# Stating the last semaphore wait first, and implied waits once, in a decoder layer on eight cores

**Profiler page.** One profiled execution on the slowest core, in us unless ns is written; L12 is line 12 of the kernel. 1 busy time (PEld: TensorE's weight loads), 2 busy tenths in 40 slices (PEclk: granted clock), 3 DMA queues, 4 the chain that ended last, 5 costly groups with the idle time before them and its releaser, 6 DMA issues. The chain is left out here.

```text
span 146.4 us, 3508 instructions; the slowest of 8 cores (141.7 to 146.4 us)
## 1 busy us (share of the span) xinstructions
PE 117.4 (80%) x1302; PEld 84.2 (57%) x1302; DVE 116.1 (79%) x278; ACT 84.4 (58%) x159; POOL 66.6 (45%) x106
## 2 busy tenths in 40 slices
PE   5679899794769999999998798866898767768750
PEld 5557788443515383576757585643766646656530
DVE  1256999999668686583899887889968999999980
ACT  3347021105762994618486944365487899896562
POOL 8120089997000234805627874143525447540382
PEclk9969999999999999999999999999689999999997
DMA  3899999991000000000000000000000000000013
GB/s 96 196 286 243 186 200 336 370 284 35 4 0 0 4 0 2 0 4 0 4 4 2 0 0 7 0 0 4 0 0 4 0 0 2 2 4 0 0 36 108
DMA packets 11328, 8.88 MB, mean 61 GB/s; under 512 B 1328, under 2 KB 11056, under 8 KB 11312
## 3 DMA queue, kind: packets, MB, share of 16 engines
q1 hardware_dynamic: 10624, 8.28, 20.6%
q10 hardware_dynamic: 688, 0.39, 1.0%
HBM read 8.14 MB, written 0.52 MB: 59 GB/s over the span
## 5 line engine op out<-in xcount | busy, mean ns | idle before, releaser
L1098 DVE SCALAR_TENSOR_TENSOR stage<-bank,conv_sb,stage 128x127 f32<-128x127 f32 x64 | 17.4, 340 | 0.1
L536 POOL TENSOR_TENSOR oT_l<-o,oT_h 128x512 f16<-128x512 f32 x8 | 9.2, 1158 | 17.1 <-ACT oT_h L625 17.0
L1373 PE MATMUL bank<-xt_h,w_h 128*128 128x256 f16 x40 | 11.5, 287 | 3.1 <-DVE xt_l L927 2.3
L683 ACT ACTIVATE probT<-bank 128x512 f32<-128x512 f32 x16 | 8.6, 602 | 8.5 <-PE bank L1470 8.5
L971 DVE TRANSPOSE_TENSOR_REDUCE tmax<-bank 128x16 f32<-128x512 f32 x16 | 10.0, 683 | 4.1 <-PE bank L1453 2.8
L744 ACT ACTIVATE stage<-bank,conv_sb 128x128 f32<-128x128 f32 x32 | 11.8, 461 | 1.8 <-PE bank L1373 1.8
L385 POOL TENSOR_TENSOR qT<-qT,prob2T 128x512 f32<-128x512 f32 x6 | 7.5, 1274 | 10.0 <-DVE prob2T L961 9.9
L1024 DVE TENSOR_TENSOR bank<-bank,maskT 128x512 f32<-128x512 f32 x16 | 10.3, 691 | 2.0 <-PE bank L1573 1.8
L1373 PE MATMUL bank<-xt_l,w_h 128*128 128x256 f16 x40 | 11.5, 288 | 0.0
L1373 PE MATMUL bank<-xt_h,w_l 128*128 128x256 f16 x40 | 11.5, 287 | 0.0
L452 POOL TENSOR_TENSOR ve<-mv,eps_ln 128x1 f32<-128x1 f32 x12 | 2.3, 190 | 20.3 <-DVE mv L1010 12.3
(11 more groups left out here) (169 smaller groups left out, 336.7 us busy)
## 6 DMA issues: line engine op xcount, KB each, us to landing
stage<-in_w_t SPq DMA_DIRECT2D x2, 1024.0 KB, 9.4
stage<-in_w_qkv SPq DMA_DIRECT2D x8, 128.0 KB, 5.9
prob2T<-in_w_o SPq DMA_DIRECT2D x1, 1024.0 KB, 11.2
stage<-in_w_qkv SPq DMA_DIRECT2D x2, 256.0 KB, 4.0
ct_in<-in_ctx_t SPq DMA_DIRECT2D x2, 256.0 KB, 5.8
x_in<-in_x SPq DMA_DIRECT2D x1, 512.0 KB, 7.8
out<-x_in SPq DMA_DIRECT2D x4, 128.0 KB, 1.7
xt_in<-in_x_t ACTq DMA_DIRECT2D x2, 128.0 KB, 4.9
```

The costliest lines, as they stand in the source:

```text
L536: pool.tensor_tensor(oT_l[:, b % 2, 4 * p:4 * (p + 1), :].rearrange("p c s -> p (c s)"), o[:, b % 2, 4 * p * S:4 * (p + 1) * S], oT_h[:, b ...
L683: act.activation(probT[:, b % 2, g, :, :].rearrange("p i s -> p (i s)"), bank[A_S[b][g]][:, :], ACT.Exp).then_inc(a_exp, 1)
L1098: last = dve.scalar_tensor_tensor(y[c][:, k, :, dst], src[:, m, :, frm], conv_sb[:, k, tap:tap + 1], y[c][:, k, :, dst], ALU.mult, ALU.add)
L1373: last = mm(out_, lhsT, rhs, start=(k == 0), stop=(k == n - 1))
```

**Starting point.**

| what | value |
|---|---|
| time, median of 3 runs | 148.71 us (148.11 to 158.86) |
| the profiled execution: its time is the span of its slowest core, core 4 | 146.4 us |
| spans of the 8 cores in it | 141.7 to 146.4 us |
| TensorE matmul busy | 117.4 us (80%), 1302 instructions |
| VectorE busy | 116.1 us (79%), 278 instructions |
| ScalarE busy | 84.4 us (58%), 159 instructions |
| GpSimd busy | 66.6 us (45%), 106 instructions |
| mean granted TensorE clock of core 4 | 0.971 |

**Computes.**

```python
# x: (32, 128, 256); context: (32, 128, 256); mask: (32, 1, 128, 128)
x = _layernorm(x + attn(x, Wq, Wkv, Wo, bo))                      # 16 heads of 64, 4 key heads, rotary
x = _layernorm(x + xattn(x, ctx, ctx, mask, Wq, bq, ..., Wo, bo)) # 16 heads of 16
x = _layernorm(x + ffn(x, w1, conv_w, conv_b, w2))                # 256 -> 1024 -> 256
# ffn: bit_linear(silu(conv3(bit_linear(x, w1))), w2), where
# bit_linear rounds x to 8 bits by token and w to -1, 0, 1 by its mean
```

**Modification.** In some forty calls, the wait that ends last in the trace is moved to the first place, and a wait that an earlier call of the same engine has already made sure of is stated only in the first call that needs it. The instructions, their order, their tiles and the banks stay as they are. The core of the diff (the other calls are of the same two kinds):

```diff
@@ c_token_dq, GpSimd
                 pool.wait_ge(c_clip, c + 1)
-                pool.wait_ge(w_mean, 1)
+                if c == 0:
+                    pool.wait_ge(w_mean, 1)
@@ a_exps, ScalarE
-                act.wait_ge(a_shifted, b + 1)
-                wait_from(act, a_weighed, 2 * (b - 1))
-                wait_from(act, a_summed, b - 1)
+                if g == 0:
+                    act.wait_ge(a_shifted, b + 1)
+                    wait_from(act, a_weighed, 2 * (b - 1))
+                    wait_from(act, a_summed, b - 1)
@@ c_centre, ScalarE
-                act.wait_ge(l_conv, 16)
                 act.wait_ge(c_up, nth(c, i))
                 if c >= BACK:
                     act.wait_ge(c_hturned, nth(c - BACK, i))
+                if c == 0 and i == 0:
+                    act.wait_ge(l_conv, 16)
@@ c_left_tap, VectorE
-                dve.wait_ge(l_conv, 16)
                 dve.wait_ge(c_mid, nth(c, i))
@@ a_scores, TensorE
-                for done, value in last_of(ROT_DONE, [(n, half) for n in range(3 if b < 2 else 6) for half in range(2)]):
-                    pe.wait_ge(done, value)
+                if b % 2 == 0:
+                    for done, value in last_of(ROT_DONE, [(n, half) for n in range(3 if b < 2 else 6) for half in range(2)]):
+                        pe.wait_ge(done, value)
@@ b_scores, TensorE
-                pe.wait_ge(b_k, 2 * KC)
                 pe.wait_ge(b_q, b + 1)
+                if b == 0:
+                    pe.wait_ge(b_k, 2 * KC)
@@ c_project_up, TensorE
-                pe.wait_ge(w_q, 1)
-                pe.wait_ge(c_xl, c + 1)
+                if i == 0:
+                    pe.wait_ge(c_xl, c + 1)
+                if c == 0 and i == 0:
+                    pe.wait_ge(w_q, 1)
@@ c_project_down, TensorE
-                pe.wait_ge(w_q, 2)
                 pe.wait_ge(c_hq, nth(c, PARTS[c] - 1))
+                if c == 0:
+                    pe.wait_ge(w_q, 2)
```

More of the change, by code:

```diff
@@ L444, in a_xbias @@
             def a_xbias(b):
-                pool.wait_ge(l_x, 16)
-                pool.wait_ge(l_bo, 16)
+                if b == 0:
+                    pool.wait_ge(l_x, 16)
+                    pool.wait_ge(l_bo, 16)
                 pool.tensor_tensor(x_in[:, b, :], x_in[:, b, :], bo_t[:, :], ALU.add).then_inc(a_xb, 1)
@@ L466, in x1_bias @@
             def x1_bias(b):
-                pool.wait_ge(l_xbias, 64)
                 pool.wait_ge(a_x1, b + 1)
+                if b == 0:
+                    pool.wait_ge(l_xbias, 64)
                 pool.tensor_tensor(x_in[:, b, :], x1[:, b, :], xbo_t[:, :], ALU.add).then_inc(a_x1b, 1)
@@ L664, in ternary_round @@
             def ternary_round(j):
-                act.wait_ge(k_magic, 2)
-                act.wait_ge(w_scaled, 1)
+                if j == 0:
+                    act.wait_ge(w_scaled, 1)
+                    act.wait_ge(k_magic, 2)
                 act.activation(stage_w[j], stage_w[j], ACT.Identity, scale=wscale[:, j:j + 1], bias=magic[:, 0:1]).then_inc(w_rounded, 1)
@@ L679, in a_exps @@
             def a_exps(b, g):
-                act.wait_ge(a_shifted, b + 1)
-                wait_from(act, a_weighed, 2 * (b - 1))
-                wait_from(act, a_summed, b - 1)
+                if g == 0:
+                    act.wait_ge(a_shifted, b + 1)
+                    wait_from(act, a_weighed, 2 * (b - 1))
+                    wait_from(act, a_summed, b - 1)
                 act.activation(probT[:, b % 2, g, :, :].rearrange("p i s -> p (i s)"), bank[A_S[b][g]][:, :], ACT.Exp).then_inc(a_exp, 1)
             def a_spreads(b, p):
-                act.wait_ge(a_spread, b + 1)
+                if p == 0:
+                    act.wait_ge(a_spread, b + 1)
                 wait_from(act, a_oT, count(2, b - 2, p))
-                if b == 1:
+                if b == 1 and p == 0:
                     for done, value in last_of(ROT_DONE, ((3, 0), (3, 1))):
@@ L698, in b_keys @@
             def b_keys(c, e):
-                act.wait_ge(k_keys, 2)
-                act.wait_ge(b_kproj, c + 1)
+                if e == 0:
+                    act.wait_ge(b_kproj, c + 1)
+                if c == 0 and e == 0:
+                    act.wait_ge(k_keys, 2)
                 act.activation(k2T[:, c, e, :], bank[B_K[c]][:, :], ACT.Identity, scale=kscale[:, e:e + 1],
@@ L704, in b_queries @@
             def b_queries(b):
-                act.wait_ge(l_xbias, 64)
                 act.wait_ge(b_qproj, b + 1)
                 wait_from(act, b_scored, b - 1)
+                if b == 0:
+                    act.wait_ge(l_xbias, 64)
                 for c in range(KC):
@@ L712, in b_exps @@
             def b_exps(b, j):
[L713 to L719, removed]
+                if j == 0:
+                    act.wait_ge(b_shifted, b + 1)
+                    wait_from(act, b_weighed, b - 1)
+                    if b == 0:
+                        act.wait_ge(wo_lo, 1)
+                    if b == 1:
+                        for done, value in last_of(ROT_DONE, ROT_DONE):
+                            act.wait_ge(done, value)
                 act.activation(prob2T[:, b % 2, j, :, :].rearrange("p i s -> p (i s)"), bank[B_S[b][j]][:, :], ACT.Exp).then_inc(b_exp, 1)
@@ L952, in a_rope @@
                 turned = [turned_at(n, half) for half in range(2)]
-                dve.wait_ge(t_copied, 1)
+                dve.wait_ge(a_proj, projected(n, 0))
+                if n == 0:
+                    dve.wait_ge(t_copied, 1)
                 if n > 2:
@@ L956, in a_rope @@
                         dve.wait_ge(done, value)
-                dve.wait_ge(a_proj, projected(n, 0))
                 dve.tensor_tensor(to[0], near, cosine, ALU.mult)
@@ L967, in a_col_max @@
             def a_col_max(b, g):
-                dve.wait_ge(k_max, 2)
                 dve.wait_ge(a_scored, count(G, b, g))
+                if b == 0 and g == 0:
+                    dve.wait_ge(k_max, 2)
                 wait_from(dve, a_mturned, b - 1)
@@ L980, in a_own_blocks @@
             def a_own_blocks(b):
-                dve.wait_ge(k_mask, 1)
                 dve.wait_ge(a_nmax, b + 1)
+                if b == 0:
+                    dve.wait_ge(k_mask, 1)
                 wait_from(dve, a_shifted, b - 1)
@@ L1012, in b_values @@
             def b_values(z):
-                dve.wait_ge(l_xbias, 64)
-                dve.wait_ge(k_v, 1)
                 dve.wait_ge(b_vproj, z + 1)
+                if z == 0:
+                    dve.wait_ge(l_xbias, 64)
+                    dve.wait_ge(k_v, 1)
                 dve.scalar_tensor_tensor(v2[:, 2 * z:2 * z + 2, :, 0, :], bank[B_V[z]][:, :].rearrange("p (b n d) -> p b n d", b=2, n=XH),
@@ L1020, in b_mask_scores @@
             def b_mask_scores(b, j):
-                dve.wait_ge(m_copied, 1)
-                dve.wait_ge(b_scored, b + 1)
+                if j == 0:
+                    dve.wait_ge(b_scored, b + 1)
+                if b == 0 and j == 0:
+                    dve.wait_ge(m_copied, 1)
                 at = bank[B_S[b][j]][:, :].rearrange("p (i s) -> p i s", i=4)
@@ L1410, in a_project_k @@
             def a_project_k(z, *free):
-                pe.wait_ge(w_lo, 1)
                 pe.wait_ge(a_xl, KC * (z + 1))
+                if z == 0:
+                    pe.wait_ge(w_lo, 1)
                 take(free)
@@ L1424, in a_project_q @@
                 z, y = q // 2, q % 2
-                pe.wait_ge(w_lo, 2 * y + 3)
-                pe.wait_ge(a_xl, KC * (z + 1))
+                if z == 0 and half == 0:
+                    pe.wait_ge(w_lo, 2 * y + 3)
+                if y == 0 and half == 0:
+                    pe.wait_ge(a_xl, KC * (z + 1))
                 take(free)
@@ L1435, in a_project_v @@
             def a_project_v(z, *free):
-                pe.wait_ge(w_lo, NPIECE)
+                if z == 0:
+                    pe.wait_ge(w_lo, NPIECE)
                 pe.wait_ge(a_xl, KC * (z + 1))
@@ L1476, in a_weigh @@
                 pe.wait_ge(a_exp, count(4, b, 2 * p + 1))
-                pe.wait_ge(a_v, b // 2 + 1)
+                if p == 0:
+                    pe.wait_ge(a_v, b // 2 + 1)
                 take(free)
@@ L1485, in a_sums @@
             def a_sums(b, *free):
-                pe.wait_ge(k_sum, 2)
                 pe.wait_ge(a_exp, 4 * b + 4)
+                if b == 0:
+                    pe.wait_ge(k_sum, 2)
                 take(free)
@@ L1496, in a_spread_inverse @@
             def a_spread_inverse(b, *free):
-                pe.wait_ge(k_head, 1)
                 pe.wait_ge(a_inv, b + 1)
+                if b == 0:
+                    pe.wait_ge(k_head, 1)
                 take(free)
@@ L1508, in a_project_out @@
             def a_project_out(b, p, *free):
-                pe.wait_ge(wo_lo, 1)
                 pe.wait_ge(a_oT, count(2, b, p))
+                if b == 0 and p == 0:
+                    pe.wait_ge(wo_lo, 1)
                 take(free)
@@ L1525, in b_project_k @@
```

(11 more changed lines are left out.)

**Forecast.** It took TensorE, running without pause in attention, and behind 98 us a chain of waits hopping between engines as bounds. Savings of 0.3 to 0.6 us there and up to 0.5 before, off 148.7, gave 147.9 us, between 146.2 and 149.0.

**Effect.** The edit saved 1.1% of the run time.

The changed kernel took 147.62 us against 148.47 us, medians of 20 executions each; the ratio is 0.9889 with a 95% interval of 0.9847 to 0.993, so it is faster by about 1.1%.

What follows compares the result with a forecast made beforehand.

Steps and rivals of the forecast that it cites:

- a sum of 0.4 to 1.1 us: Whole kernel: 0.3 to 0.6 us on the late chain plus up to 0.5 us before 98 us, off 148.7 us.
- The reading of which wait rides: GpSimd call at line 508: the first-stated wait rides on the instruction; the second shows up alone at 121.31 us, ahead.
- The price of a place: Calls whose late wait stands second: they start 0.14 us after their releaser instead of 0.04, so 0.10 us a place.
- The place it was priced on: Scores of batch 3: late wait read as standing second, start 0.14 us after their releaser.
- six places on the late chain: Scores, two up projections, two left taps, one centre tap: 0.05 to 0.10 us each, 0.3 to 0.6 us together.
- How the sum was split: Behind 98 us 0.3 to 0.6 us; before it up to 0.5 us at perhaps five places where TensorE really waits.
- the self-attention part, where calls follow without a pause: TensorE in the attention part: stand-alone waits have passed before the engine reaches them, so removing or turning them is worth nothing.
- The slower way, an additional low granted clock: TensorE idles longer between calls, the clock falls in one more stretch: about 2 us more, 150.5 us; over 2% slower 0.05.

**Why the prediction was right, and where a step missed.**

The forecast was 147.9 us, a little faster and well within 2%, from a sum of 0.4 to 1.1 us; measured were 147.62 us against 148.47. Its own terms add up to 0.3 to 1.1 us. That the two medians lie 0.85 us apart, near the middle of the sum, is partly luck, since both contain executions of more than 157 us. The firmer number is a core's span, the mean over cores with a mean granted clock above 0.95: 143.96 us before and 143.14 after, 0.82 us less.

**The main cause.** In a call with several waits, the one stated first rides on the instruction and the others stand alone in front of it. Where the wait that ends last stands alone and its engine is held up by it, the instruction starts about 0.1 us late. The change puts that wait first. Turning the order alone, with every wait kept, shortened the stretch from the first self-attention shift to the last down projection from 97.36 to 96.65 us, which is all that the whole change does there. Dropping 40 implied waits that already stood behind, 27 wait instructions, left it at 97.34 to 97.36. Adding one passed wait to each of 48 TensorE calls cost 0.53 us ahead of the late wait and nothing behind it. The semaphores recorded in the trace show the turn itself: before the change, the first weight load of each of cross-attention's four output projections carries the wait for the weight, and the wait for its data stands alone and starts 0.08 us ahead of it; after the change the weight load carries the wait for its data. The reading of which wait rides, from one GpSimd call whose second-stated wait showed up 2 us before its instruction, held.

**The price of a place was right.** It was forecast as 0.10 us, from 0.14 us of issue where the late wait stood second against 0.04 where it stood first. Idle time of TensorE before two output projections fell from 0.81 to 0.71 and from 0.57 to 0.47 us, and before the scores of cross-attention's batch 1 from 0.72 to 0.61. The Trainium skill, Perfetto Trace Analysis, says under "Tensor Engine Instruction (MATMUL, LD_WEIGHTS)" that an instruction is decoded first and then waits in a queue, and under "Sequencer-only Instruction (DRAIN, etc)" that there the sequencer itself waits and fetches the next instruction afterwards. A wait that stands alone is taken here as an instruction of that second kind. The trace agrees with that picture: what follows a late wait that stands alone comes about 0.1 us later.

**The place it was priced on did not change.** The forecast counted the scores of batch 3 in cross-attention among six places on the late chain, by their 0.14 us of issue. That start is released by the negated maximum on VectorE, a bank wait that the call takes behind its own waits, before the change and after it. Its issue is still 0.14 us, and its idle time went from 0.70 to 0.69. The price was right, but the wait read as the late one was the wrong one: the releaser in the timeline's bracket had to be matched with a wait in the call.

**How the sum was split was off.** Of the 0.71 us some 0.45 were won before 98 us and some 0.25 behind, worked out from the starts of TensorE's calls, medians over the cores at full clock. The forecast had up to 0.5 before, and 0.3 to 0.6 behind, from six places at 0.05 to 0.10 us. Behind 98 us VectorE's starts, read in the same way, come forward in three steps: 0.06 us at the sum behind batch 2's output projection, which was not among the six, 0.07 at a left tap of the convolution and 0.12 at the last left tap, whose centre tap on ScalarE also came sooner. The up projections started sooner too, but that was lost again behind them. The forecast also said of the self-attention part, where calls follow without a pause, that nothing is to be won, and called the weighing at 57.87 us the head sums. For the two calls it showed that holds: 1.01 us from start to start in both kernels. But the part is not free of waits: before the shift of batch 1 TensorE was idle for 0.17 us, for VectorE's block product; that product stated a constant's wait ahead of its own. Measured from the first shift, the shift of batch 1 came 0.09 us sooner, that of batch 3 another 0.06 and the last spreading of inverses another 0.09: 0.24 us in the part where the forecast saw no pause.

**The slower way, an additional low granted clock, did not show.** It was that TensorE, idling longer between its calls, would lose the full clock in one more stretch, for about 2 us. In both profiled executions two of eight cores drop to half the clock in the middle of the kernel, starting between 101 and 104 us. Among the cores with a mean clock above 0.95, the share with 0.988 or more was 0.45 before and 0.47 after. The price was too high as well: a drop costs the stretch about 0.9 us before (98.25 against 97.36 on core 4) and 1.0 after (97.61 against 96.65 on core 4).

**What stays open.** The ratio of 0.9889 means some 1.6 us, more than a core's 0.82 us. Part of that is which executions it counts: of the 20 of each kernel, 13 before and 11 after took less than 150 us, and all of these have means of 147.90 and 146.60, 1.3 us apart, while the ratio counts only six of the 11. The time is that of the slowest of eight cores, and which one is hit by late loads and low clock varies. Against 30 executions of before that were taken with the later kernels, in which no core's mean clock fell to 0.95 or below, the same 11 gain 0.90 us (147.50 and 146.60, with standard errors of 0.13 and 0.27). So the lower end of the interval, 0.7%, is near what the cores show. No core's trace shows the rest. The kernel with the change in the calls ahead of the first shift alone measured 0.9957 of before (0.9894 to 1.002), which excludes neither a small gain there nor none.

**What to carry to other kernels.**

In a call with several waits, state first the one that the trace shows to end last on the chain; here that was worth about 0.1 us on TensorE at each place where the engine really waits, and nothing where it does not. Waits that have passed long before can stand behind it and cost nothing that was measured, so thinning them out is tidiness. Match the releaser in the trace with a wait in the call, bank waits included, before counting a place.

**What the runs showed of the hardware.**

One wait instruction that stands alone can hold two waits: 48 waits added to calls, some of which already had others behind, made 32 instructions more (3540 against 3508), and of TensorE's wait instructions 45 then hold two, against 29 before.

The granted clock falls to half for a while in the middle of the kernel, on some cores and not on others. Busy time by window in the kernel before, core 4 (window, its length, busy time and instructions of TensorE matmul, weight load, VectorE, ScalarE and GpSimd, granted clock, DMA share, GB/s):

```profile
98.00:103.70 5.70, 3.26 (x65) 2.02 (x66) 5.43 (x14) 3.60 (x6) 2.46 (x6) 1.00 0.01 3
103.70:107.10 3.40, 3.40 (x44) 2.95 (x34) 2.72 (x8) 1.20 (x3) 1.10 (x2) 0.50 0.00 0
107.10:112.00 4.90, 4.13 (x40) 2.60 (x41) 3.87 (x14) 4.87 (x13) 2.33 (x4) 1.00 0.00 0
```

Before it fell, TensorE had been busy for 3.26 of 5.70 us; at the lower of its two levels, 1.2 GHz, it was busy throughout, and the stretch lost 0.9 us. That is more than the whole change wins on a core, and the number of cores it hits (two of eight in this profile, five of eight in that of the kernel with 48 passed waits added behind the late ones) helps decide which core is the slowest.
